# Three-layer graph network on 100,000 nodes: rank gathers three tiles behind the source rows, node tiles spread evenly, six PSUM banks for the node tiles of the last layer

## The chip, the cores and the metric

One core of one Trainium2 chip runs the whole program. The metric is the device time of one execution in microseconds (us). A profiled execution also has a span, from its first to its last instruction, which is a little shorter than its own time.

## What is computed

A graph of 100,000 nodes with 128 features each and 25,000 edges, sorted by destination, goes through one convolution, then three attention layers, with a layer norm after each of the two parts. Cut to what matters:

```python
m = jnp.concatenate([h[src], w], axis=1)                 # convolution
tmp = relu(m @ W1.T + b1)
h_N = segment_sum(tmp, dst, num_segments=100000)
x = layernorm(x + relu(jnp.concatenate([h, h_N], axis=1) @ W2.T))
for l in range(3):                                       # attention
    q, k, v, skip = h @ Wq + bq, h @ Wk + bk, h @ Wv + bv, h @ Ws + bs
    logits = sum(q[dst] * k[src], axis=-1) / sqrt(128)
    alpha = softmax of logits over the edges of one destination
    h = segment_sum(alpha[:, None] * v[src], dst) + skip  # relu after layers 0 and 1
x = layernorm(x + h)
```

Both `src` and `dst` are given as indices below 100,000. Only nodes that are some edge's destination get more than the skip path.

## The kernel before

**Two kinds of work.** *Node tiles* are the dense part, for all nodes: 196 tiles of 512 nodes, each through transposes, the products with W2 and the three Ws, and two layer norms, as if the node had no incoming edge. *Edge tiles* are the sparse part: 49 tiles (`NT`) of 512 edges. The rows of nodes that have edges are computed by the edge tiles and scattered over the node tiles' output at the end.

**Stages.** The program is a row of stages, and each is written once per engine (SyncE as `sync`, GpSimd as POOL, TensorE as PE, ScalarE as ACT, VectorE as DVE) and unrolled. Each is a software pipeline: step i works on edge tile i, i-1, i-2 and so on in its different parts. The source stage (`src_step`) gathers the edges' source rows, the destination stage (`dst_step`) the destination rows; then come layers 0, 1 and 2 (`layer_step`) and the out stage (`out_step`). In layers 0 and 1 a `fused` part behind the softmax makes the next layer's input; layer 2's part of that kind is the out stage.

**Node tiles are put between.** A table says in which steps a node tile advances: `src_nodes(i)`, `dst_nodes(i)`, `layer_nodes(l)` and `OUT_STEPS_AT`. In such a step the functions `node_pe`, `node_x`, `node_act`, `node_zy`, `node_sums`, `node_norm` and the like run beside the edge work. They are themselves a pipeline: node step n transposes tile n, multiplies tile n-1 by W2, tile n-4 by Ws of layer 0, n-5 by layer 1 and n-6 by layer 2, so that one step with a node tile holds one tile's worth of work. Before the change 47 such steps lie in the source stage, 49 in the destination stage, 27 each in layers 0 and 1, 36 in layer 2 and 22 in the out stage (the last ten of which only empty the pipeline).

**Banks.** PSUM has 8 banks in this program. The six products of a node step share three, two each: bank 0 takes the transposed x and the product h1, bank 1 the product with W2 (y) and h2, bank 2 the last product (z) and the transposed x1. So in each step L405 (h1) waits until ScalarE has read bank 0, L422 (h2) until VectorE has read y from bank 1, and L414 (the transposes of x1) until VectorE has read z from bank 2. The softmax phases of the layers, one set for each of seven groups of seven edge tiles (`group_of`), also use bank 2.

**Rank gathers.** Meanwhile the source and destination stages find, for each edge's source and destination node, the slot of that node among the sorted destinations. For tile t ScalarE counts chunk heads (L1328), VectorE turns the count into `chunk_i` at the very end of its step t+1 (L1551), POOL gathers the chunks' rows (`rank_rows(t)`, L977, two gathers), and VectorE looks the node up in them at the end of its step t+4 (L1561, `found_rows`). POOL takes its work in the order written. The row gathers of a tile (`edge_rows_in`, L983, four gathers into `er`) wait until the tile four before has left its slot of `er`, which VectorE's read L1635 (source stage) or L1679 (destination stage) ends:

```python
                edge_rows_in(t, x, src_all, g_in)
                if t >= 2:
                    rank_rows(t - 2)
```

PE's part of a source step begins with the transposes of `er` (L1069), and its queue is in order too. The out stage ends with POOL's scatters (L1030), four for each edge tile, in order of tiles; the final rows of a tile are L1886's.

Of the kernel before, what the change touches and what calls it, by code (L numbers as in the profile page):

```python
# [14 lines left out]
J = 4  # L15
# [16 lines left out]
RANK_RING = 3  # L32
# [16 lines left out]
def src_nodes(i):  # L49

    return 0 if 0 <= i < NT and i % 3 == 2 else 1


def dst_nodes(i):

    return 0 if 0 <= i < NT and i % 4 == 3 else 1
# [32 lines left out]
OUT_STEPS_AT = [i for i in range(4, NT + B_LAST) if i % 2 == 0]  # L89
# [12 lines left out]
def gnn_program(nc, x, xsrc_idx, xdst_idx, slot_ids, dst_pad, wT, w1a, w1b, w2a, w2b,  # L102
                wqT, wkT, bq, wv, bv, ws, bs, bs_col, which_part, out):
    ctx = ExitStack()
    with ctx:
# [227 lines left out]

        def node_load(sp, i, u, on):
# [20 lines left out]
        def node_pe(pe, i, u, on, between=None, z_free=None):  # L355
            if on(0):
                t, k = i, u % 4
                pe.wait_ge(x_in[k], slot_count(0, t, k, 4))
                if on(5):
                    pe.wait_ge(act_h1T, count(0, i - 5))  # L360
                elif on(1):
                    pe.wait_ge(act_xT, count(0, i - 1))
                for j in range(J):
                    mm = nc.tensor.transpose(bank[0][:, j * P:(j + 1) * P], xr[:, k, j, :], ident[:, :])  # L364
                mm.then_inc(pe_xT, 1)
            def h3():
                if on(6):
# [3 lines left out]
                    if on(7) and not on(4):  # L371
# [3 lines left out]
                    nc.tensor.matmul(bank[2][:, :].rearrange("p (j f) -> p j f", j=J), parts[:, :],  # L375
                                     bias_rows(LAST_AT, D, J), start=True, stop=False)
                    for j in range(J):
                        mm = nc.tensor.matmul(bank[2][:, j * P:(j + 1) * P], h2T[:, k, j * P:(j + 1) * P], ws_s[:, 2, :],  # L378
# [3 lines left out]
            def y():  # L382
                if on(1):
# [4 lines left out]
                    elif on(2):  # L388
                        pe.wait_ge(dve_node, step_at(i - 1, Y_STEP))
                    for j in range(J):  # L390
                        mm = nc.tensor.matmul(bank[1][:, j * P:(j + 1) * P], xT[:, k, j * P:(j + 1) * P], w2a_s[:, :],  # L391
# [7 lines left out]
            if on(4):  # L399
                t, k = i - 4, u % 2  # L400
                pe.wait_ge(act_x1T, count(0, t))
                pe.wait_ge(act_xT, count(0, min(i, DENSE_TILES - 1) if isinstance(i, int) else i))
                if on(5) and not on(0):
                    pe.wait_ge(act_h1T, count(0, t - 1))
                nc.tensor.matmul(bank[0][:, :], ws_s[:, 0, :], x1T[:, k, :], start=True, stop=True).then_inc(pe_h1, 1)  # L405
            if on(3):
                t, k = i - 3, (u - 3) % 4
                pe.wait_ge(dve_node, step_at(t + 2, X1_STEP))
                if on(6):
# [3 lines left out]
                for j in range(J):  # L413
                    mm = nc.tensor.transpose(bank[2][:, j * P:(j + 1) * P], x1[:, k, j, :], ident[:, :])  # L414
# [1535 lines left out]
```

## Time and profile before

| | |
|---|---|
| three runs | 2528.76, 2535.58, 2538.13 us; median 2535.58 |
| profiled execution: its own time | 2539.02 us |
| profiled execution: its span | 2537.2 us |
| granted TensorE clock, mean over the span | 0.941 |
| PE busy | 2142.4 us, 84% of the span |
| DVE busy | 2004.2 us, 79% |
| ACT busy | 1740.8 us, 69% |
| POOL busy | 1332.7 us, 53% |
| DMA traffic | 422.65 MB, mean 167 GB/s |

A share of busy time is a mean over six stages with different limits. An engine's instructions run in the order written, each with waits on semaphores of other engines and of DMA transfers. A row of waits says for how long an engine stood before a line, and what ended it.

### The profile page before, as it was taken

How to read it: one execution, taken by the hardware profiler on the slowest of the kernel's cores; microseconds unless marked ns; L12 is line 12 of the kernel's file. 1: busy time of each engine (PE TensorE's matmuls, PEld its weight loads, DVE VectorE, ACT ScalarE, POOL GpSimd, SP SyncE). 2: the span in 40 equal slices, each digit the busy share in tenths (PEclk: the TensorE clock that was granted, in tenths of full speed). 3: DMA queues.
4: the chain of work that ended last, by engine and by line, in shares of the span. 5: the costliest groups of instructions: out<-in, count | busy, mean ns of one | idle time of the engine just before them, and what ended most of it. 6: DMA issues, size and time to landing. Idle time of an engine off the chain costs nothing. (4 is left out here: it accounts for less than half of the span.)

```text
span 2537.2 us, 52427 instructions
## 1 busy us (share of the span) xinstructions
PE 2142.4 (84%) x14280; PEld 1701.3 (67%) x14280; DVE 2004.2 (79%) x9886; ACT 1740.8 (69%) x3996; POOL 1332.7 (53%) x1381
## 2 busy tenths in 40 slices
PE   5788888888999999989899999899998878588881
PEld 4666666667788778867676657677656656477771
DVE  6555655566899999999889879888868788689992
ACT  2456665566878888877677777677776555378882
POOL 2445444543167777625666225666325656236676
PEclk9888998899999999999999999999999899799996
DMA  8455555555556666535677655677755445456561
GB/s 108 129 154 169 150 162 149 150 169 146 168 173 184 188 187 188 164 120 164 188 226 219 200 161 163 188 224 222 204 159 155 139 139 151 105 171 192 173 210 52
DMA packets 563584, 422.65 MB, mean 167 GB/s; under 512 B 82484, under 2 KB 490464, under 8 KB 563295
## 3 DMA queue, kind: packets, MB, share of 16 engines
q1 hardware_dynamic: 518959, 330.25, 44.8%
q0 software_dynamic: 43904, 88.44, 12.7%
q8 instruction: 120, 1.97, 0.3%
q10 hardware_dynamic: 432, 0.60, 0.2%
q14 instruction: 169, 1.38, 0.2%
HBM read 225.91 MB, written 194.74 MB: 166 GB/s over the span
## 5 line engine op out<-in xcount | busy, mean ns | idle before, releaser
L983 POOL DMA_INDIRECT er<-u,slot_rows x588 | 567.5, 965 | 547.0 <-issue 335.5
L977 POOL DMA_INDIRECT found_rows<-table_d,chunk_i x196 | 189.5, 967 | 348.1 <-DVE chunk_i L1551 302.3
L464 ACT ACTIVATE ob<-zb,fbias,ri 128x128 f32<-128x128 f32 x784 | 320.7, 482 | 4.5 <-DMA out_rows<-ob 4.5
L1030 POOL DMA_INDIRECT out_rows<-hT,logit_c x196 | 195.3, 997 | 149.2 <-issue 145.8
L983 POOL DMA_INDIRECT er<-in_x,dst_all x196 | 191.7, 978 | 83.5 <-issue 61.4
L730 DVE SCALAR_TENSOR_TENSOR g1T<-bseg,g1T,bank 128x128 f32<-128x128 uint8 x567 | 196.4, 346 | 45.7 <-PE bank L1248 25.9
L556 DVE TENSOR_SCALAR x<-yb,mv,ri 128x128 f32<-128x128 f32 x784 | 223.2, 356 | 0.0
L430 ACT ACTIVATE xT<-bank 128x512 f32<-128x512 f32 x196 | 116.3, 593 | 154.5 <-PE bank L364 154.1
L983 POOL DMA_INDIRECT er<-in_x,src_all x196 | 186.1, 950 | 67.5 <-issue 58.8
L378 PEld LDWEIGHTS bank<-ws_s,h2T 128*128 128x128 f32 x1568 | 212.2, 196 | 8.8
L391 PE MATMUL bank<-w2a_s,xT 128*128 128x128 f32 x1568 | 211.6, 279 | 0.7 <-DVE ri L537 0.7
L378 PE MATMUL bank<-ws_s,h2T 128*128 128x128 f32 x1568 | 211.5, 279 | 0.0
L517 DVE TENSOR_TENSOR zb<-bank,x 128x512 f32<-128x512 f32 x196 | 135.0, 689 | 96.3 <-PE bank L378 58.4
L422 PE MATMUL bank<-h1T,ws_s 128*128 128x512 f32 x392 | 203.9, 602 | 0.0
L405 PE MATMUL bank<-x1T,ws_s 128*128 128x512 f32 x392 | 201.7, 596 | 0.0
L391 PEld LDWEIGHTS bank<-w2a_s,xT 128*128 128x128 f32 x1568 | 195.3, 196 | 0.9 <-ACT xT L430 0.9
L414 PEld LDWEIGHTS bank<-ident,x 128*128 128x128 f32 x784 | 96.0, 141 | 130.3 <-issue 73.8
L442 ACT ACTIVATE h1T<-bank,bscol_s 128x512 f32<-128x512 f32 x196 | 132.9, 678 | 67.9 <-PE bank L405 66.4
L1234 PE MATMUL bank<-a_s,hT 128*128 128x129 f32 x1176 | 173.0, 293 | 0.0
L477 DVE BATCH_NORM_STATS2 stat<-zb 128x6 f32<-128x128 f32 x784 | 169.4, 278 | 0.0
L477 DVE BATCH_NORM_STATS2 stat<-yb 128x6 f32<-128x128 f32 x784 | 167.7, 276 | 0.1
L1314 ACT ACTIVATE hr<-hr,zcol,alpha_c 128x128 f32<-128x128 f32 x392 | 160.3, 481 | 9.0 <-DVE alpha_c L1803 8.6
(251 smaller groups left out, 5570.2 us busy)
## 6 DMA issues: line engine op xcount, KB each, us to landing
xr<-in_x SPq DMA_DIRECT2D x196, 256.0 KB
u<-e SPq DMA_DIRECT2D x196, 256.0 KB, 3.1
out_rows<-ob SPq DMA_DIRECT2D x196, 256.0 KB
hs_d<-er SPq DMA_DIRECT2D x147, 256.0 KB, 2.6
u<-r SPq DMA_DIRECT2D x98, 256.0 KB
hr<-hs_d SPq DMA_DIRECT2D x98, 256.0 KB, 3.5
bseg<-seg_d SPq DMA_DIRECT2D x147, 128.0 KB, 4.0
msg_d<-mrow SPq DMA_DIRECT2D x49, 256.0 KB, 2.5
```

The lines of the kernel that those rows point to most:

```text
L378: mm = nc.tensor.matmul(bank[2][:, j * P:(j + 1) * P], h2T[:, k, j * P:(j + 1) * P], ws_s[:, 2, :], start=False, stop=j == J - 1)
L391: mm = nc.tensor.matmul(bank[1][:, j * P:(j + 1) * P], xT[:, k, j * P:(j + 1) * P], w2a_s[:, :], start=True, stop=True)
L405: nc.tensor.matmul(bank[0][:, :], ws_s[:, 0, :], x1T[:, k, :], start=True, stop=True).then_inc(pe_h1, 1)
L422: nc.tensor.matmul(bank[1][:, :], ws_s[:, 1, :], h1T[:, k, :], start=True, stop=True).then_inc(pe_h2, 1)
L464: op = nc.scalar.activation(ob[:, k, j, :], zb[:, u % 4, j, :], ACT.Identity, scale=ri[:, u % 4, 0, j:j + 1], bias=fbias[:, u % 4, j:j + 1])
L477: op = nc.vector.bn_stats(st[:, j, :], src[:, j, :])
L556: op = nc.vector.tensor_scalar(x1[:, (u - 2) % 4, j, :], yb[:, u % 2, j, :], mv[:, r, 1, j, 0:1], ri[:, (u - 7) % 4, 1, j:j + 1], ALU.subt ...
L730: nc.vector.scalar_tensor_tensor(g1T[:, k, j * P:(j + 1) * P], segs[:, j, 1, :], before, ps[:, j * P:(j + 1) * P], ALU.mult, ALU.add).then ...
L977: gp.indirect_dma_start(found_rows[:, k, j, :], None, table_d, bass.IndirectOffsetOnAxis(chunk_i[:, c], 0)).then_inc(rank_in[k], 16)
L983: gp.indirect_dma_start(er[:, t % 4, j, 0:D], None, rows, bass.IndirectOffsetOnAxis(ids[:, t * J + j:t * J + j + 1], 0)).then_inc(done[t % ...
L1030: gp.indirect_dma_start(out, bass.IndirectOffsetOnAxis(scat_all[:, t * J + j:t * J + j + 1], 0), hT[:, t * T + j * P:t * T + (j + 1) * P], ...
L1234: mm = nc.tensor.matmul(ps[j // 2][:, j % 2, :], hT[:, t * T + j * P:t * T + (j + 1) * P], a_s[:, l, :], start=False, stop=j % 2 == 1)
```

## The change

1. `rank_rows` for a tile stands three tiles behind the row gathers instead of two, in both gather stages (`RANK_LAG = 3`); the ring of `found_rows` stays at three.
2. The tables of node tiles: 43 steps with one in the source stage (was 47), 45 in the destination stage (49), 25 each in layers 0 and 1 (27), 48 in layer 2 (36), and 22 in the out stage, as before, but from step 4 to 36 instead of 4 to 46. The steps without a node tile are steps 1 and 3 of each five (was one of three) in the source stage, one of three (was one of four) in the destination stage, one of six (was one of three) in layer 2. Layers 0 and 1 lose those of steps 9 and 11.
3. In layer 2 the six products of a node step have banks 0, 1, 2, 5, 6 and 7, one each (`APART`). The waits for shared banks go; each product waits for the read of its own bank in the step before. A softmax phase now waits for VectorE's read of z of the node step before it, in place of ScalarE's read of x1.

```diff
-RANK_RING = 3
+RANK_RING, RANK_LAG = 3, 3
...
 def src_nodes(i):
 
+    return 0 if 0 <= i < NT and i % 5 in (1, 3) else 1
+
+
+def dst_nodes(i):
+
     return 0 if 0 <= i < NT and i % 3 == 2 else 1
-
-
-def dst_nodes(i):
-
-    return 0 if 0 <= i < NT and i % 4 == 3 else 1
...
     if l < LAYERS - 1:
-        return [i for i in range(FIRST, NT) if i < 12 or i % 7 in (3, 6)]
-    return [i for i in range(FIRST, NT - 2) if i < 0 or i % 3 != 2]
+        return [i for i in range(FIRST, NT) if i < 9 or i % 7 in (3, 6)]
+    return [i for i in range(FIRST, NT + 8) if (i < NT - 1 and i % 6 != 5) or i in (NT, NT + 1, NT + 3, NT + 5, NT + 7)]
...
-OUT_STEPS_AT = [i for i in range(4, NT + B_LAST) if i % 2 == 0]
+OUT_STEPS_AT = [i for i in range(4, NT + B_LAST) if i % 3 != 2]
...
+        SHARED, APART = (0, 1, 2, 0, 1, 2), (0, 1, 2, 5, 6, 7)
...
-        def node_pe(pe, i, u, on, between=None, z_free=None):
+        def node_pe(pe, i, u, on, between=None, z_free=None, banks=SHARED):
+            b_x, b_y, b_z, b_h1, b_h2, b_t = (bank[k] for k in banks)
+            apart = banks != SHARED
...
                 pe.wait_ge(act_x1T, count(0, t))
-                pe.wait_ge(act_xT, count(0, min(i, DENSE_TILES - 1) if isinstance(i, int) else i))
-                if on(5) and not on(0):
+                if not apart:
+                    pe.wait_ge(act_xT, count(0, min(i, DENSE_TILES - 1)))
+                if on(5) and (apart or not on(0)):
                     pe.wait_ge(act_h1T, count(0, t - 1))
...
-                if on(6):
+                if on(6) and not apart:
                     pe.wait_ge(dve_node, step_at(i, Z_STEP))
                 elif on(4):
                     pe.wait_ge(act_x1T, count(0, i - 4))
...
-                pe.wait_ge(dve_node, step_at(min(i, DENSE_TILES) if isinstance(i, int) else i, Y_STEP))
-                if on(6) and not on(1):
+                if not apart:
+                    pe.wait_ge(dve_node, step_at(min(i, DENSE_TILES), Y_STEP))
+                if on(6) and (apart or not on(1)):
                     pe.wait_ge(act_h2T, count(0, t - 1))
...
                 edge_rows_in(t, x, src_all, g_in)
-                if t >= 2:
-                    rank_rows(t - 2)
+                if t >= RANK_LAG:
+                    rank_rows(t - RANK_LAG)
...
                 edge_rows_in(t, x, dst_all, tg_in)
-                rank_rows(NT + t - 2)
-            rank_rows(2 * NT - 2)
-            rank_rows(2 * NT - 1)
+                rank_rows(NT + t - RANK_LAG)
+            for r in range(2 * NT - RANK_LAG, 2 * NT):
+                rank_rows(r)
...
                         held = max([k for k in nodes_at if k < i], default=None)
-                        if held is not None:
+                        if held is not None and fused:
                             pe.wait_ge(act_x1T, count(0, min(nodes_at[held] - 3, DENSE_TILES - 1)))
+                        elif held is not None:
+                            pe.wait_ge(dve_node, step_at(nodes_at[held], Z_STEP))
```

**POOL, the beginning of the source stage.** `er` rows are the four row gathers of a tile, `found_rows` rows the two rank gathers; S_pe0 and S_dve0 free a slot of `er`. Before:

```order
L983 DMA er<-in_x,src_all 128x128 [waits s_src,s_id]
L983 DMA er<-in_x,src_all 128x128 x11
L977 DMA found_rows<-table_d,chunk_i 128x128 [waits s_table,chunk_ready]
L977 DMA found_rows<-table_d,chunk_i 128x128
L983 DMA er<-in_x,src_all 128x128 x4
L977 DMA found_rows<-table_d,chunk_i 128x128 [waits chunk_ready]
L983 DMA er<-in_x,src_all 128x128 [waits S_pe0,S_dve0]
L983 DMA er<-in_x,src_all 128x128 x3
```

And with the change, where the lines of these two are L991 and L985:

```order
L991 DMA er<-in_x,src_all 128x128 [waits s_src,s_id]
L991 DMA er<-in_x,src_all 128x128 x15
L985 DMA found_rows<-table_d,chunk_i 128x128 [waits s_table,chunk_ready]
L985 DMA found_rows<-table_d,chunk_i 128x128
L991 DMA er<-in_x,src_all 128x128 [waits S_pe0,S_dve0]
L991 DMA er<-in_x,src_all 128x128 x3
```

Four tiles of row gathers instead of three stand ahead of the first rank gathers, and each later pair of rank gathers stands behind one more tile of row gathers.

**PE, a node step of layer 2.** The rows are the products of one node step in their order, with the semaphores that each waits on: act_... count ScalarE's reads, dve_node VectorE's steps. Before:

```order
L364 MATMUL bank<-ident,xr 128x128 [waits act_h1T,x_in2]
L375 MATMUL bank<-biases,parts 128x512 [waits act_x1T,act_h2T]
L378 MATMUL bank<-ws_s,h2T 128x128 x4
L391 MATMUL bank<-w2a_s,xT 128x128 [waits act_h2T,act_xT]
L405 MATMUL bank<-x1T,ws_s 128x512 [waits act_xT,act_x1T]
L414 MATMUL bank<-ident,x 128x128 [waits dve_node]
L422 MATMUL bank<-h1T,ws_s 128x512 [waits dve_node,act_h1T]
```

With the change:

```order
L369 MATMUL bank<-ident,xr 128x128 [waits act_xT,act_h1T,x_in2]
L380 MATMUL bank<-biases,parts 128x512 [waits dve_node,act_x1T,act_h2T]
L383 MATMUL bank<-ws_s,h2T 128x128 x4
L396 MATMUL bank<-w2a_s,xT 128x128 [waits dve_node,act_h2T,act_xT]
L411 MATMUL bank<-x1T,ws_s 128x512 [waits act_h1T,act_x1T]
L420 MATMUL bank<-ident,x 128x128 [waits act_x1T,dve_node]
L429 MATMUL bank<-h1T,ws_s 128x512 [waits act_h2T,act_h1T]
```

The order is the same. L411 no longer waits for ScalarE's read of x in the same step, L429 no longer for VectorE, and L420 waits for VectorE's x1 (two node steps older) and no longer for its read of z in the same step; L380 and L396 now wait for VectorE's read of the step before.

## Rows read from the trace of the kernel before

**Rows 1.** Windows: source stage, layer 2, its end, out stage; columns as printed first
```profile
core 0: us, PE busy (x) PEld busy (x) DVE busy (x) ACT busy (x) POOL busy (x), PEclk, DMA share, GB/s
54.00:622.00 568.00, 459.52 (x2934) 372.57 (x2934) 327.05 (x1682) 339.54 (x797) 263.58 (x278) 0.88 0.55 151
...
1911.00:2196.00 285.00, 226.97 (x1542) 179.69 (x1542) 229.19 (x1291) 157.49 (x305) 170.44 (x180) 0.93 0.49 147
2196.00:2233.00 37.00, 15.30 (x92) 13.69 (x93) 17.81 (x55) 11.79 (x28) 0.00 (x0) 0.62 0.46 95
2233.00:2405.00 172.00, 152.33 (x1087) 126.67 (x1085) 167.44 (x785) 146.92 (x375) 103.86 (x104) 1.00 0.58 178
```

**Rows 2.** Waits of the source stage (54 to 622 us): total us, times, longest
```profile
POOL found_rows L977 <- DVE chunk_i L1551: 244.3, 44, 35.3
...
PE bank L1069 <- DMA er<-in_x,src_all: 107.6, 31, 9.9
```

**Rows 3.** Timeline of POOL, DVE and PE, one turn: start us, us, instruction
```profile
379.90 0.16 DVE L1551 TENSOR_SCALAR chunk_i<-chunk_n 128x2 int32<-128x2 f32 x1
380.87 0.94 POOL L977 DMA_INDIRECT found_rows<-table_d,chunk_i  x1 [2.73 <-DVE chunk_i L1551]
...
383.44 0.95 POOL L983 DMA_INDIRECT er<-in_x,src_all  x1 [0.30 <-issue]
...
387.19 0.94 POOL L983 DMA_INDIRECT er<-in_x,src_all  x1 [0.30 <-issue]
...
391.18 0.99 PE L1069 MATMUL bank<-ident,er 128*128 128x128 f32 x4 [4.23 <-DMA er<-in_x,src_all]
...
402.87 0.60 PE L1069 MATMUL bank<-ident,er 128*128 128x128 f32 x4
...
415.16 0.17 DVE L1551 TENSOR_SCALAR chunk_i<-chunk_n 128x2 int32<-128x2 f32 x1
...
415.37 1.12 PE L1069 MATMUL bank<-ident,er 128*128 128x128 f32 x4 [2.39 <-DMA er<-in_x,src_all]
...
423.66 0.16 DVE L1551 TENSOR_SCALAR chunk_i<-chunk_n 128x2 int32<-128x2 f32 x1
```

**Rows 4.** Windows of few steps: source (with, without node tile), layers, destination
```profile
1182.40:1224.60 42.20, 34.95 (x241) 26.36 (x239) 37.47 (x208) 27.85 (x55) 26.07 (x27) 0.95 0.54 164
397.00:406.90 9.90, 9.90 (x74) 8.16 (x73) 8.15 (x43) 8.35 (x20) 0.71 (x1) 1.00 0.50 144
421.10:433.70 12.60, 8.21 (x45) 6.76 (x44) 3.88 (x20) 4.73 (x11) 7.54 (x8) 0.73 0.53 154
1147.70:1176.60 28.90, 28.90 (x207) 23.20 (x206) 27.59 (x161) 20.87 (x46) 17.31 (x18) 1.00 0.59 178
1911.40:1913.90 2.50, 1.45 (x15) 1.49 (x16) 0.90 (x10) 0.00 (x0) 0.00 (x0) 1.00 0.59 171
913.00:944.00 31.00, 28.51 (x218) 25.05 (x217) 29.84 (x158) 26.34 (x71) 23.52 (x25) 1.00 0.65 189
```

**Rows 5.** L1886, the final rows: all 49, then 20 of them; first and last start
```profile
L1886 DVE TENSOR_TENSOR hT<-bank,hr x49: 657/684/692, 2232.6 to 2487.8; 128x512 f32<-128x512 f32 x49
L1886 DVE TENSOR_TENSOR hT<-bank,hr x20: 681/682/684, 2239.5 to 2355.6; 128x512 f32<-128x512 f32 x20
```

**Rows 6.** L1030, the last 85 scatters: first and last start
```profile
L1030 POOL DMA_INDIRECT out_rows<-hT,logit_c x85: 971/972/1392, 2415.2 to 2527.8; - x85
```

**Rows 7.** Timeline of the destination stage, POOL and DVE
```profile
922.62 0.94 POOL L977 DMA_INDIRECT found_rows<-table_d,chunk_i  x1 [0.30 <-issue]
...
924.36 0.32 DVE L1561 SCALAR_TENSOR_TENSOR matched<-found_rows,src_f,place 128x128 bf16<-128x128 f32 x1
```

**Rows 8.** Waits of layer 2 (1911 to 2196 us)
```profile
DVE junk L1812 <- PE bank L1234: 21.8, 12, 2.7
...
PEld bank L414 <- DVE zb L517: 11.1, 10, 1.9
```

**Rows 9.** Landings of the stores of er: in layer 0 (1246 to 1437 us), over the run
```profile
hs_d<-er SPq DMA_DIRECT2D x32, 256.0 KB, 3.1
...
hs_d<-er SPq DMA_DIRECT2D x147, 256.0 KB, 2.6
```

More of the change, by code:

```diff
@@ L360, in node_pe @@
                     pe.wait_ge(act_h1T, count(0, i - 5))
-                elif on(1):
+                if on(1) and (apart or joined or not on(5)):
                     pe.wait_ge(act_xT, count(0, i - 1))
                 for j in range(J):
-                    mm = nc.tensor.transpose(bank[0][:, j * P:(j + 1) * P], xr[:, k, j, :], ident[:, :])
+                    mm = nc.tensor.transpose(b_x[:, j * P:(j + 1) * P], xr[:, k, j, :], ident[:, :])
                 mm.then_inc(pe_xT, 1)
@@ L370, in h3 @@
                     pe.wait_ge(act_x1T, count(0, min(i - 4, DENSE_TILES - 1) if isinstance(i, int) else i - 4))
-                    if on(7) and not on(4):
+                    if on(7) and (apart or joined or not on(4)):
                         pe.wait_ge(dve_node, step_at(i - 1, Z_STEP))
@@ L387, in y @@
                         pe.wait_ge(act_h2T, count(0, i - 6))
-                    elif on(2):
+                    if on(2) and (apart or joined or not on(6)):
                         pe.wait_ge(dve_node, step_at(i - 1, Y_STEP))
                     for j in range(J):
-                        mm = nc.tensor.matmul(bank[1][:, j * P:(j + 1) * P], xT[:, k, j * P:(j + 1) * P], w2a_s[:, :],
+                        mm = nc.tensor.matmul(b_y[:, j * P:(j + 1) * P], xT[:, k, j * P:(j + 1) * P], w2a_s[:, :],
                                               start=True, stop=True)
@@ L401, in node_pe @@
                 pe.wait_ge(act_x1T, count(0, t))
-                pe.wait_ge(act_xT, count(0, min(i, DENSE_TILES - 1) if isinstance(i, int) else i))
-                if on(5) and not on(0):
+                if not apart:
+                    pe.wait_ge(act_xT, count(0, min(i, DENSE_TILES - 1)))
+                if on(5) and (apart or not on(0)):
                     pe.wait_ge(act_h1T, count(0, t - 1))
-                nc.tensor.matmul(bank[0][:, :], ws_s[:, 0, :], x1T[:, k, :], start=True, stop=True).then_inc(pe_h1, 1)
+                nc.tensor.matmul(b_h1[:, :], ws_s[:, 0, :], x1T[:, k, :], start=True, stop=True).then_inc(pe_h1, 1)
             if on(3):
@@ L418, in node_pe @@
                 pe.wait_ge(act_h1T, count(0, t))
-                pe.wait_ge(dve_node, step_at(min(i, DENSE_TILES) if isinstance(i, int) else i, Y_STEP))
-                if on(6) and not on(1):
+                if not apart:
+                    pe.wait_ge(dve_node, step_at(min(i, DENSE_TILES), Y_STEP))
+                if on(6) and (apart or not on(1)):
                     pe.wait_ge(act_h2T, count(0, t - 1))
-                nc.tensor.matmul(bank[1][:, :], ws_s[:, 1, :], h1T[:, k, :], start=True, stop=True).then_inc(pe_h2, 1)
+                nc.tensor.matmul(b_h2[:, :], ws_s[:, 1, :], h1T[:, k, :], start=True, stop=True).then_inc(pe_h2, 1)
         def node_x(act, i, u, on):
@@ L430, in node_x, with node_act @@
                 nc.scalar.activation(xT[:, k, :], bank[0][:, :], ACT.Copy).then_inc(act_xT, 1)
-        def node_act(act, i, u, on):
+        def node_act(act, i, u, on, banks=SHARED):
+            b_h1, b_h2, b_t = (bank[k] for k in banks[3:])
             if on(2) or on(7):
@@ L447, in node_act @@
                     act.wait_ge(pe_h1, count(0, t - 2))
-                nc.scalar.activation(x1T[:, k, :], bank[2][:, :], ACT.Copy).then_inc(act_x1T, 1)
+                nc.scalar.activation(x1T[:, k, :], b_t[:, :], ACT.Copy).then_inc(act_x1T, 1)
             if on(5):
@@ L1264, in layer_step @@
                         nc.tensor.matmul(bank[6][:, :], ws_s[:, l, :], hT[:, t * T:(t + 1) * T], start=True, stop=False)
-                    node_pe(pe, *node, z_free=soft_reads(l, i))
+                    if not fused and i == FIRST:
+                        pe.wait_ge(relu_ready, b0)
+                        pe.wait_ge(b_rows, b0)
+                        pe.wait_ge(b_v[1], 4 * b0)
+                    node_pe(pe, *node, z_free=soft_reads(l, i), banks=SHARED if fused else APART)
                 layer_steps(l, layer_step)
             wait_all(pe, layer_end(LAYERS - 1))
+            pe.wait_ge(act_h1T, count(0, OUT_NODES - 5))
+            pe.wait_ge(act_h2T, count(0, OUT_NODES - 6))
+            pe.wait_ge(act_x1T, count(0, OUT_NODES - 4))
             def out_step(i, u, on, node):
@@ L1446, in layer_step @@
                     node_x(act, *node)
-                    node_act(act, *node)
+                    node_act(act, *node, banks=SHARED if fused else APART)
                 layer_steps(l, layer_step)
```

11 lines of the change are left out of this document (6 added, 5 removed).

## The prediction

> **What bounds the kernel now.** I read the time by stretches first (the table of windows), then the waits inside each stretch, then the timeline of one turn. The profiled execution took 2539.0 us, 1.8 outside its span; it stands 3.4 us above the median of the runs shown.
>
> The source stage is the only one that waits for long. Its 48 steps take 568.0 us, PE is busy for 459.5 of them at a granted clock of 0.88 (2.4 GHz, with stretches at 1.2 after it stood), and no other engine for more than 340 [rows 1]. The waits say why: POOL stood 244.3 us before its rank gathers until VectorE's `chunk_i` was there, and PE stood 107.6 us before the transposes of `er` [rows 2]. The turn in the timeline joins the two [rows 3]: `chunk_i` of tile 27 is written at 379.90, the rank gathers of tile 27 follow at 380.87, the four row gathers of tile 30 stand behind them on POOL (383.44 to 388.13), PE takes them at 391.18 after 4.23 us of waiting, begins the next step at 402.87, and VectorE writes `chunk_i` of tile 30 at 415.16. That is a loop of 35.3 us which must go round once in **three** steps, 11.8 us each. It closes because the rank gathers stand two tiles behind the row gathers.
>
> Elsewhere VectorE is full: 29.84 of 31.00 us in four steps of the destination stage [rows 4], 167.4 of 172 in the out stage, but only 229.2 of 285 in layer 2, and 17.8 of 37 in the last softmax phases behind it [rows 1]. At the very end POOL alone is at work: the last result of VectorE starts at 2487.8 [rows 5], the last scatter at 2527.8 [rows 6].
>
> **Price of a node tile.** In layer 0's first steps, each with a node tile, five steps hold 28.90 us of PE and 27.59 of VectorE; a step of layer 2 without one holds 1.45 and 0.90 [rows 4]. So a node tile costs 28.90/5 - 1.45 = **4.33 us of PE** and 27.59/5 - 0.90 = **4.62 us of VectorE**.
>
> **Source stage.** With the lag at three, row gathers of tile t stand behind `chunk_i` of tile t-4: the same loop has four steps. From `chunk_i` to PE's start it takes 11.3 us [rows 3]. Then comes one PE step, and from the next step's start to `chunk_i` 12.3 us with a node tile in that step (402.87 to 415.16), or 8.3 without (415.37 to 423.66) [rows 3]. A step with a node tile takes 9.90 us, all of it PE [rows 4]. One without has 9.90 - 4.33 = 5.6 us of PE as the lower bound; the upper is 8.21, PE's busy time in such a step at clock 0.73, which at full clock is 6.0 [rows 4]; I take 6.1. Under the new table (steps 1 and 3 of each five without) four steps in a row last at least 32.0 us, and 35.8 where two node steps touch. The loop needs 11.3 + 9.9 + 8.3 = 29.5, or 11.3 + 6.1 + 12.3 = 29.7, or, where they touch, 33.5. It fits with 2.3 us to spare, so **PE's own work is next**: 28 x 9.9 + 20 x 6.1 = 399, with some 3% for what does not fit, 410. POOL issues every 1.25 us (383.44 to 387.19 for three) [rows 3], 7.5 for the six of a step, below 410/48 = 8.5. Term: **-158**; ends -168 (399) and -90 (every step at 9.9). The clock's part is in it: PE gets 1.00 where it does not stand.
>
> **Destination stage.** Four node tiles fewer are 18.5 us of VectorE, but POOL needs 7.5 us a step and a little for its own waits, say 7.7, while the stage already runs at 31.0/4 = 7.75. So little comes of it. The rank gathers are now issued one tile later: the last gather of the place where tile 27's will stand is issued at 922.62, ends at 923.56, and VectorE looks up tile 27's rows at 924.36 [rows 7], 0.8 us later. Landing took 3.1 us in the turn above, so VectorE will wait up to 2 us in some steps. The new loop, from freed `er` over four row gathers (5.0), two rank gathers (2.5), landing (3.0), the lookup and the next step's start up to the read that frees `er` (some 4.2, an estimate), is 14.7 us for two steps, 7.3 each, under POOL's pace. Term: **-3**; ends -18 and +25.
>
> **Layers 0 and 1.** Steps 8 to 14 take 42.2 us with five node tiles [rows 4]; with three, 42.2 - 9.2 = 33, but their 28 gathers need 35. Term: **-7 each**, -14; ends -18 and -6.
>
> **Layer 2.** Before step 2 there is one node tile less, -4.6. In the window of 285 us, 39 node tiles stand instead of 30: VectorE's work becomes 229.2 + 9 x 4.62 = 271. The six banks remove PE's waits for VectorE's and ScalarE's reads of the same step (11.1 us of weight loads before L414), and what makes VectorE wait for PE (21.8 us before L1812) shrinks as PE gets ahead [rows 8]. No row shows six banks. Ends: 271, VectorE without a gap, and 271 + 56 = 327, today's idle time kept. Layer 0's dense steps, 27.59 of 28.90 us, 95%, are nearest: 285, and I add 4 for softmax phases in steps without a node tile. Term +4. Behind it, steps 50, 52, 54 and 56 put four tiles, 18.5 us of VectorE, into 37 us of which it works 17.8 [rows 1]. The phases go in single file, so most is added: **+13**, ends 0 and +18.5. Layer 2 in all +12.
>
> **Out stage.** The same 22 node tiles, earlier. Today's pace is 116.1/19 = 6.11 us a step [rows 5]; two node tiles in three steps add 4.62/6, 6.88 a step. Scatters cannot catch up: 84 of them took 112.6 us, 5.4 per tile [rows 6]. The last node tile is at step 36, after which VectorE is faster than the scatters. From the first final tile, 206 us to step 37, 3 to the scatter of tile 31, 18 tiles x 5.3 = 95, tail 8 (2528.8 to 2537.2): 312 against 304.6 today (2232.6 to 2537.2). Term: **+8**; ends 0 and +15.
>
> Sum: -158 - 3 - 14 + 12 + 8 = -155. From 2539.0 that is 2384; the median being lower, I say **2383**.
>
> **What speaks against it.** The source stage must move in 410 us what it moves in 568: its DMA share of 0.55 becomes some 0.75. Stores of `er` landed in 3.1 us where layer 0 runs at 0.75, and in 2.6 over the whole run [rows 9]: 0.5 us more, inside the 2.3 to spare. The Trainium skill ("DMA: Bandwidth & Descriptors", Latency and other measured facts) puts HBM access at 0.2 us on average and 2 us at high load; by that, up to 1.8 us more, the source stage would still fit, and the destination stage would lose some 25 us: about 2408.
>
> **The rivals.**
> - *Banks to the floor* (0.10): VectorE has no gaps in layer 2's window, 271 instead of 289: 2365. For it speaks that PE no longer depends on VectorE's reads of the same step. The rule for it is in the Trainium skill ("Perfetto Trace Analysis", Matmuls): rotate independent matmul groups through different banks, so that reading one overlaps the next. Against it: softmax phases wait whatever the bank.
> - *Banks without use* (0.15): the 56 us of idle time stay, 327: 2421. For it speaks that most of PE's waits there come from the softmax and from L1812, which the banks leave as they are.
> - *Later landing* (0.12): with landing L, the destination loop is (11.7 + L)/2 a step and the source loop (30.5 + L)/4. At L = 5.5 that is 8.6 and 9.0: +44 and +22, 2449.
> - *The order is not the cause* (0.04): row gathers come too late for another reason (slots of `er`); only four node tiles are saved, -17 in place of -158: 2524. Against it: POOL's wait ends with `chunk_i`, which VectorE writes last in its step, and the slot is freed by the read `ey` in the middle of the same step.
> - *Rank rows late, slower than before* (0.04): the same landing decides, in VectorE's lookup. Against my forecast the destination stage loses 48 x (11.7 + L)/2 - 370 = 24L - 89 and the source stage 48 x (30.5 + L)/4 - 410 = 12L - 44; the gain of 155 is used up at L = 8 us; at 11 it is +175 and +88, 2646. Against it: 3 us seen.
>
> **The numbers.** My forecast gets 0.55. Its own spread (source 400 to 430, layer 2 to both sides) is 2350 to 2415; with two of the rivals the range becomes 2345 to 2455. A measurement can tell about 0.5% (13 us) from no change: faster 0.92 (forecast, both bank rivals, later landing), within 0.04 (the order), slower 0.04.
>
> **What would show it.** Right: PE's wait before the transposes of `er` under 15 us, granted clock near 1.00, node steps of 9.9 us; the destination stage within 368 to 375 us with POOL issuing without pause; layer 2's window near 289 us; last scatter some 40 us or more behind VectorE's last result. Wrong: PE still stands for `er`; VectorE stands before the lookup L1561 in each destination step; layer 2 above 310.

## The result, and the profile after

The changed kernel takes **2407.47 us** (median of 8 runs, 2401.73 to 2416.24), the kernel before, timed in turn with it, 2534.54. The ratio is 0.950 [0.948, 0.952]: 127 us less. The forecast was 2383, 24 us too low, in a range of 2345 to 2455; the profiled execution took 2401.35, with a span of 2399.6. That is 6 us below its median, and the profiled execution of before lay 4 us above its own, so the two spans differ by 137.6 us and not by 127.

The windows of the profile after, in the order of the program: source stage, one step with and one without a node tile, entry of the destination stage, destination stage, layer 2, its end, out stage, tail.

```profile
core 0: us, PE busy (x) PEld busy (x) DVE busy (x) ACT busy (x) POOL busy (x), PEclk, DMA share, GB/s
53.00:439.00 386.00, 380.32 (x2817) 319.17 (x2817) 310.02 (x1585) 311.64 (x762) 258.46 (x272) 1.00 0.79 215
264.60:274.60 10.00, 10.00 (x76) 8.21 (x75) 8.98 (x54) 8.39 (x22) 7.07 (x8) 1.00 0.69 195
274.60:279.90 5.30, 5.30 (x43) 4.73 (x42) 3.47 (x10) 4.25 (x11) 4.08 (x5) 1.00 0.64 196
439.00:532.00 93.00, 87.75 (x561) 67.57 (x560) 77.73 (x388) 71.93 (x162) 22.93 (x24) 0.98 0.55 166
532.00:900.00 368.00, 330.91 (x2462) 286.82 (x2461) 339.83 (x1787) 298.13 (x805) 267.04 (x276) 1.00 0.59 176
1715.00:2027.00 312.00, 260.14 (x1803) 206.73 (x1801) 268.89 (x1492) 195.04 (x387) 170.67 (x180) 0.95 0.49 149
2027.00:2087.00 60.00, 39.77 (x203) 32.02 (x202) 36.55 (x160) 32.99 (x68) 0.00 (x0) 0.77 0.39 91
2087.00:2344.00 257.00, 220.11 (x1594) 188.99 (x1592) 245.23 (x1133) 217.24 (x561) 158.07 (x159) 0.98 0.59 180
2344.00:2399.00 55.00, 0.00 (x0) 0.00 (x0) 2.07 (x13) 5.05 (x14) 35.96 (x37) 0.50 0.13 39
```

Beside [rows 1]: the source stage fell from 568 to 386 us, PE is now busy for all but 6 of them, and its granted clock rose from 0.88 to 1.00 of 2.4 GHz. Layer 2 went the other way, from 285 to 312, and its end from 37 to 60. In layer 2 VectorE has 269 us of work, and stands idle for 43; before it had 229 and stood for 56.

The waits of the source stage, the two lines that answer to [rows 2], then one of the destination stage (engine, line waited at, releaser: total us, times, longest):

```profile
POOL found_rows L985 <- DVE chunk_i L1569: 60.0, 25, 23.7
...
PE bank L1077 <- DMA er<-in_x,src_all: 0.7, 2, 0.4
...
DVE matched L1579 <- DMA found_rows<-table_d,chunk_i: 25.4, 15, 3.0
```

PE's wait of 107.6 us for `er` is gone, and POOL's for `chunk_i` fell from 244.3 to 60.0, 23.7 of it in one piece. The timeline of a turn, which answers to [rows 3], has PE's first transpose of a step, then VectorE and POOL:

```profile
150.41 0.60 PE L1077 MATMUL bank<-ident,er 128*128 128x128 f32 x4
160.36 0.60 PE L1077 MATMUL bank<-ident,er 128*128 128x128 f32 x4
170.32 0.60 PE L1077 MATMUL bank<-ident,er 128*128 128x128 f32 x4
175.67 0.60 PE L1077 MATMUL bank<-ident,er 128*128 128x128 f32 x4
...
162.73 0.16 DVE L1569 TENSOR_SCALAR chunk_i<-chunk_n 128x2 int32<-128x2 f32 x1
172.66 0.16 DVE L1569 TENSOR_SCALAR chunk_i<-chunk_n 128x2 int32<-128x2 f32 x1
...
163.71 0.96 POOL L985 DMA_INDIRECT found_rows<-table_d,chunk_i  x1 [0.30 <-issue]
...
173.64 0.98 POOL L985 DMA_INDIRECT found_rows<-table_d,chunk_i  x1 [2.73 <-DVE chunk_i L1569]
```

`chunk_i` is written at 162.73 and POOL, just done with the row gathers in front, takes it at 163.71 without having stood. Ten us later it stood 2.73 us for the next, and PE began its steps on time all the same: the slack is used by POOL, not by PE. Steps last 9.95 and 5.35 us. With 28 of one sort and 20 of the other, 28 x 10.0 + 20 x 5.3 = 386.

The end of the program, answering to [rows 5, 6]: final rows (all, then the first 20), and the last 139 scatters.

```profile
L1904 DVE TENSOR_TENSOR hT<-bank,hr x49: 656/684/693, 2087.1 to 2343.7; 128x512 f32<-128x512 f32 x49
...
L1904 DVE TENSOR_TENSOR hT<-bank,hr x20: 679/681/692, 2094.0 to 2222.2; 128x512 f32<-128x512 f32 x20
...
L1038 POOL DMA_INDIRECT out_rows<-hT,logit_c x139: 969/972/1470, 2200.0 to 2390.1; - x139
```

The out stage takes 2399.6 - 2087.1 = 312.5 us from its first final tile to the end of the span, where it took 304.6. Its first steps go at 128.2/19 = 6.75 us.

Stage by stage, each from the first to the last of VectorE's instruction that stands once in its steps:

| us | before | after | difference | term of the prediction |
|---|---|---|---|---|
| source stage | 567.8 | 385.7 | -182.1 | -158 |
| into the destination stage | 88.3 | 92.7 | +4.4 | 0 |
| destination stage | 372.5 | 368.2 | -4.3 | -3 |
| layers 0 and 1 | 579.0 | 571.6 | -7.4 | -14 |
| into layer 2 | 92.7 | 87.4 | -5.3 | -4.6 |
| layer 2, steps 2 to 50 | 284.1 | 312.4 | **+28.3** | +4 |
| end of layer 2 | 37.1 | 59.6 | **+22.5** | +13 |
| out stage and tail | 304.6 | 312.5 | +7.9 | +8 |

Three more places (the start and the gaps around layer 0) make -1.6 together; the sum is -137.6, the difference of the two spans. The source stage brought 24 us more than forecast, and the window and the end of layer 2 took back 51 us where 17 were forecast.

### The profile page after: what moved, and what is told of

Read it like the earlier page. It is cut to its first block and busy times, and to the rows that moved or that the text cites. A ratio compares the mean times of both kernels' runs of the same rounds, so it can differ in the third digit from the quotient of the medians.

```text
span 2399.6 us, 52473 instructions
## 1 busy us (share of the span) xinstructions
PE 2091.0 (87%) x14280; PEld 1667.9 (70%) x14280; DVE 2006.5 (84%) x9886; ACT 1737.0 (72%) x4000; POOL 1327.8 (55%) x1381
## 5 line engine op out<-in xcount | busy, mean ns | idle before, releaser
L991 POOL DMA_INDIRECT er<-u,slot_rows x588 | 566.2, 963 | 557.7 <-issue 330.7
L985 POOL DMA_INDIRECT found_rows<-table_d,chunk_i x196 | 187.7, 957 | 161.7 <-DVE chunk_i L1569 108.6
L991 POOL DMA_INDIRECT er<-in_x,dst_all x196 | 189.7, 968 | 90.1 <-issue 76.7
L991 POOL DMA_INDIRECT er<-in_x,src_all x196 | 187.5, 957 | 67.7 <-issue 54.2
L396 PE MATMUL bank<-w2a_s,xT 128*128 128x128 f32 x1568 | 214.3, 281 | 0.4 <-DVE ri L545 0.4
L429 PE MATMUL bank<-h1T,ws_s 128*128 128x512 f32 x392 | 204.8, 604 | 0.0
L411 PE MATMUL bank<-x1T,ws_s 128*128 128x512 f32 x392 | 203.1, 600 | 0.0
L396 PEld LDWEIGHTS bank<-w2a_s,xT 128*128 128x128 f32 x1568 | 197.8, 198 | 0.7 <-issue 0.7
L420 PEld LDWEIGHTS bank<-ident,x 128*128 128x128 f32 x784 | 96.1, 142 | 128.1 <-issue 78.0
```

Of the source, the lines that this page charges most:

```text
L396: mm = nc.tensor.matmul(b_y[:, j * P:(j + 1) * P], xT[:, k, j * P:(j + 1) * P], w2a_s[:, :], start=True, stop=True)
L411: nc.tensor.matmul(b_h1[:, :], ws_s[:, 0, :], x1T[:, k, :], start=True, stop=True).then_inc(pe_h1, 1)
L429: nc.tensor.matmul(b_h2[:, :], ws_s[:, 1, :], h1T[:, k, :], start=True, stop=True).then_inc(pe_h2, 1)
L985: gp.indirect_dma_start(found_rows[:, k, j, :], None, table_d, bass.IndirectOffsetOnAxis(chunk_i[:, c], 0)).then_inc(rank_in[k], 16)
L991: gp.indirect_dma_start(er[:, t % 4, j, 0:D], None, rows, bass.IndirectOffsetOnAxis(ids[:, t * J + j:t * J + j + 1], 0)).then_inc(done[t % ...
```

## Experiments

The theory after this reading: the lag alone removes the waits of the source stage; the tables shorten the source stage and lengthen layer 2 by more; the six banks do little, since the waits that are left in layer 2 come from the softmax. Its rivals: that the banks brought something, or cost something; that the tables were needed for the source stage. Each ratio is to the kernel before, timed in turn with the experiment on one chip. The texts put on record before a run call the runs e1 to e10; the headings give these names. Stages are compared as in the table above, one profile for each kernel.

**The lag undone, all else kept** (e1).

```diff
-RANK_RING, RANK_LAG = 3, 3
+RANK_RING, RANK_LAG = 3, 2
```

> The changed kernel with the rank gathers two tiles behind again; node tables and banks as changed. Theory (the order on POOL closes the loop of 35 us over three steps): source stage back to some 11.5 us a step, 550 us instead of 386, the wait for er back near 100 us, total about 2407 + 165 = 2570. Rival (the new table of node tiles did it): source stage stays near 390 us, total 2410 to 2430.

Measured 2565.19 us, ratio 1.0135 [1.0108, 1.0162]: **30 us slower than before**. The source stage's window, and its waits:

```profile
55.00:611.00 556.00, 429.01 (x2813) 350.18 (x2812) 309.26 (x1585) 322.21 (x761) 263.47 (x278) 0.87 0.57 150
```

```profile
POOL found_rows L985 <- DVE chunk_i L1569: 242.9, 36, 30.4
...
PE bank L1077 <- DMA er<-in_x,src_all: 126.7, 27, 8.7
```

Four node tiles fewer and more even steps leave the source stage at 556 us, 12 less than before; both waits are back, and the clock is 0.87. The loop over three steps bounds it, not the work.

**The lag alone**, in the kernel before (e5).

```diff
-                if t >= 2:
-                    rank_rows(t - 2)
+                if t >= RANK_LAG:
+                    rank_rows(t - RANK_LAG)
```

> The kernel before with only the rank gathers three tiles behind. Theory (the banks change nothing, as in e2): same as e3, 2381 to 2391, the whole gain and 20 us more than the full change. Rival (the six banks slow layer 2 a little at its old table: 291.5 us in e3 against 284.1 before): total 2377 to 2381, layer 2 at 284.

Measured 2377.20 us, ratio 0.9382 [0.9366, 0.9397]: 159 us less than before and 30 less than the full change. The windows are the source stage, layer 2 and its end:

```profile
54.70:460.40 405.70, 398.05 (x2932) 332.59 (x2930) 326.89 (x1681) 327.27 (x797) 258.24 (x272) 1.00 0.78 210
1746.00:2033.00 287.00, 229.27 (x1542) 180.82 (x1542) 229.16 (x1286) 157.42 (x305) 171.21 (x180) 0.92 0.50 145
2033.00:2070.00 37.00, 15.42 (x91) 13.71 (x92) 18.14 (x57) 11.69 (x28) 0.00 (x0) 0.57 0.44 95
```

One edit gives the whole gain: the source stage goes to 405.7 with its old table, PE at work for 398, and layer 2 stays near what it was (286.8 against 284.1). With and without the lag, the tables and banks together cost about 30 us. The total was expected at 2381 to 2391, as with six banks, and missed that; it lies in the range of the rival by which six banks cost something at this table (2377 to 2381).

**The tables of before, with lag and six banks** (e3). The four tables are put back; the rest is the changed kernel.

> The changed kernel (lag three, six banks) with the node tables of before: 47, 49, 27, 27, 36 and 22 steps. Theory (a step with a node tile costs 4.7 us in the source stage, next to nothing in the destination stage, and over 4 in layer 2): source 32 x 10.0 + 16 x 5.35 = 406 (+20), destination +4, layers 0 and 1 with their ends +13, layer 2 284 (-28) and its end 37 (-22), out stage -8: total about 2386, below the changed kernel. Rival (the even spread is needed by the longer loop): source stage at 430 or more, total 2410 to 2440.

Measured 2386.13 us, ratio 0.9423 [0.9404, 0.9441], 21 us less than the full change. The source stage is 22 longer (407.8), but layer 2's window (291.5) is 21 shorter, its end (36.6) 23 shorter, and the tail behind the last final tile 11.4 shorter. So the tables account for 21 of the 30 us. The other 9 lie between this kernel and the lag alone, which differ in banks only; 4.7 of them are in layer 2 (291.5 against 286.8), the others lie in pieces of 1 to 2 us over stages whose products have the same banks in both. In layer 2 the two traces differ by 2.6 us in steps 8 and 29, which hold no node tile, and by 2.5 in steps with a granted clock below 1.00; the other steps are alike. What makes these 9 us was not tested and stays open.

**Three banks, with lag and new tables** (e2). `node_pe` and `node_act` get the shared banks in layer 2, and a softmax phase waits for ScalarE's read of x1 as before.

```diff
-                    node_pe(pe, *node, z_free=soft_reads(l, i), banks=SHARED if fused else APART)
+                    node_pe(pe, *node, z_free=soft_reads(l, i))
...
-                    node_act(act, *node, banks=SHARED if fused else APART)
+                    node_act(act, *node)
```

> The changed kernel with three shared banks in layer 2. Theory (the banks are of little use, since z still shares bank 2 with the softmax): layer 2 from step 2 to 50 within 312 to 320 us, total 2405 to 2415. Rival (the banks carry the 48 node tiles): layer 2 at 330 us or more, total above 2425.

Measured 2405.45 us, ratio 0.9489 [0.9464, 0.9515], the changed kernel's own time within its interval. Layer 2's window is 312.9 against 312.4. PE and the weight loads wait again for reads of the same step, here for VectorE's read of z:

```profile
PEld bank L420 <- DVE zb L525: 18.2, 13, 2.1
...
DVE zb L525 <- issue: 14.6, 20, 1.4
DVE junk L1828 <- PE bank L1242: 11.2, 7, 2.5
...
PE bank L420 <- DVE zb L525: 7.7, 8, 1.3
```

and it costs nothing at this table: VectorE's own waits, those before z (`zb`) and `junk`, are nearly the same in the changed kernel (14.6 and 11.9 us, below). The six banks removed waits of an engine that was not the one waited for last.

**The softmax in a bank of its own** (e6). What waits were left to VectorE? In the changed kernel's layer 2:

```profile
PEld bank L380 <- issue: 27.8, 15, 3.3
...
DVE zb L525 <- issue: 14.6, 20, 1.2
DVE junk L1830 <- PE bank L1244: 11.9, 7, 2.7
...
PE bank L380 <- DVE lane_a L1816: 9.0, 3, 3.1
...
PE bank L380 <- DVE lane_e L1793: 7.5, 5, 2.0
PE bank L380 <- DVE row_x L1805: 7.0, 4, 2.0
```

L380 is the first product of z, in bank 2, and `lane_a`, `lane_e` and `row_x` are the softmax's: with six banks for the node tile, z still shares its bank with the softmax, and waits for the softmax's reads (`z_free`). The test moves the softmax of layer 2 to bank 5; for that, h1 goes back to the bank of x. Both waits between the two go, z's for the softmax and the softmax's for VectorE's read of z; the test does not tell them apart.

```diff
-        SHARED, APART = (0, 1, 2, 0, 1, 2), (0, 1, 2, 5, 6, 7)
+        SHARED, APART = (0, 1, 2, 0, 1, 2), (0, 1, 2, 0, 6, 7)
...
-                        nc.tensor.transpose(bank[2][:, 0:P], lane_a[:, :], ident[:, :]).then_inc(soft_pe, 1)
+                        nc.tensor.transpose((bank[2] if fused else bank[5])[:, 0:P], lane_a[:, :], ident[:, :]).then_inc(soft_pe, 1)
...
-                    node_pe(pe, *node, z_free=soft_reads(l, i), banks=SHARED if fused else APART)
+                    node_pe(pe, *node, z_free=soft_reads(l, i) if fused else None, banks=SHARED if fused else APART)
```

> The changed kernel with the softmax of layer 2 in bank 5, away from z in bank 2; x and h1 share bank 0 again. Theory (a step of layer 2 is bound by PE in the light softmax phases, 6.2 us busy of 6.6, and by VectorE in the heavy ones, 7.2 to 8.0 of 7.4 to 8.3; no bank levels this out): window of layer 2 at 308 to 314 us, total 2400 to 2410. Rival (z waits in bank 2 behind the softmax, and VectorE for z): window 290 to 300, total 2385 to 2395.

Measured 2393.09 us, ratio 0.9441 [0.9426, 0.9457], 14 us less than the changed kernel. This is what the rival expected (2385 to 2395); the theory on record, that no bank levels the phases out, missed. The window of layer 2, and what is left of the waits above:

```profile
1715.70:2016.00 300.30, 262.58 (x1805) 211.78 (x1804) 266.57 (x1496) 194.45 (x388) 170.54 (x180) 0.92 0.52 155
```

```profile
DVE junk L1828 <- PE bank L1242: 14.7, 9, 2.7
...
DVE zb L525 <- issue: 7.7, 6, 2.0
...
PE bank L380 <- ACT h2T L462: 0.6, 3, 0.2
```

L380 waits for no softmax read any more, and VectorE's wait for z is halved. Sorted by softmax phase (there are seven, one a step), the mean node step of layer 2 in us, with VectorE's share of it:

| phase | changed kernel: step | VectorE busy | softmax apart: step |
|---|---|---|---|
| 3 | 6.59 | 5.56 | 5.58 |
| 4 | 8.07 | 7.60 | 7.87 |
| 5 | 6.46 | 5.56 | 5.78 |
| 8 | 6.75 | 5.73 | 6.35 |
| 9 | 7.48 | 6.56 | 7.02 |

VectorE is nearly full in the heavy phase 4 and idle for about 1 us in the light ones; with the shared bank go 0.4 to 1.0 us of the light ones (3, 5, 8 and 9).

**Lag two in the destination stage alone** (e4). The 25.4 us of `found_rows` waits are VectorE's. One pair of rank gathers more ahead of the stage makes the lag two in it:

```diff
+            rank_rows(NT - RANK_LAG)
             for t in range(NT):
...
-                rank_rows(NT + t - RANK_LAG)
+                rank_rows(NT + t - RANK_LAG + 1)
```

> The changed kernel with lag three in the source stage and two in the destination stage (one pair of rank gathers moved ahead of the first destination rows). Theory (POOL's 7.5 us of gathers a step bound the destination stage, VectorE's 25 us of waits for found_rows are slack): the waits go, the stage stays at 366 to 370 us, total within 0.3% of 2407. Rival (those waits are on the path): stage about 345 us, total about 2382.

Measured 2405.22 us, ratio 0.9494 [0.9478, 0.9511]. The waits for `found_rows` are gone and the stage is 361.2 us instead of 368.2, 7.5 a step: six gathers at 1.25 us, POOL's floor. The stage was expected at 366 to 370 and missed that. The total is 2.3 us less, within the intervals, as expected; so these 7 us are seen in the stage alone.

**Fewer node tiles in layer 2** (e7). Eight of them are taken out, four from its window and four from its end, and go back to the destination stage and to layers 0 and 1.

```diff
-    return 0 if 0 <= i < NT and i % 3 == 2 else 1
+    return 0 if 0 <= i < NT and i % 4 == 3 else 1
...
-        return [i for i in range(FIRST, NT) if i < 9 or i % 7 in (3, 6)]
-    return [i for i in range(FIRST, NT + 8) if (i < NT - 1 and i % 6 != 5) or i in (NT, NT + 1, NT + 3, NT + 5, NT + 7)]
+        return [i for i in range(FIRST, NT) if i < 12 or i % 7 in (3, 6)]
+    return [i for i in range(FIRST, NT - 1) if i % 6 != 5 and i not in (9, 21, 33)]
```

> The changed kernel with eight node tiles moved out of layer 2 (48 to 40 steps, its last four steps among them): four back to the destination stage (45 to 49), two each to layers 0 and 1 (25 to 27). Theory (prices from e3: four in the destination stage 7 us, four in layers 0 and 1 together 8, against some 15 and 22 in layer 2 and at its end): total 2380 to 2390. Rival (a node tile costs its 4.6 us of VectorE wherever it stands): no change, 2403 to 2411.

Measured 2378.75 us, ratio 0.9387 [0.9371, 0.9403], 29 us less than the changed kernel, a little more than the 2380 to 2390 that were expected. Layer 2's window is 298.3 (-14.1 for four tiles), its end 36.5 (-23.0 for four); the destination stage is 374.3 (+6.1), layers 0 and 1 are +1.7 and +4.6. **A node tile costs 5.8 us in layer 2's end, 3.5 in its window, and some 1 to 2 where it was taken from.** Over all twelve profiles that price is 1.2 in the destination stage at lag three, 1.5 in layer 0 and 1.9 in layer 1.

**Versions made of these.** First the last tables with lag two in the destination stage and three banks (e8); then the same with the softmax in a bank of its own (e9); then the latter with the tables of before (e10).

> e7 with lag three only in the source stage and three banks. Theory (the destination stage then loses its waits for found_rows, 7 us in e4): 2372 to 2383, below all others. Rival (as e4 and e2 in total time: no difference from e7).

> e8's node tables (43, 49, 27, 27, 40, 22) and lag three only in the source stage, with the softmax of layer 2 in bank 5 as in e6. Theory (z behind the softmax in bank 2 costs about 1 us in each light phase step, whatever the table): layer 2's window at 284 to 290 instead of 295, total 2357 to 2367, the fastest so far. Rival (e6's gain came only from moving the late four tiles' chain, which is gone here): 2372 to 2378.

> The node tables of before (47, 49, 27, 27, 36, 22) with lag three only in the source stage and the softmax of layer 2 in bank 5. Theory (once z is free of the softmax a node tile costs about the same in the source stage, 4.65 us, as in layer 2): within 0.3% of e9. Rival (the even spread is worth something by itself): slower than e9 by 10 us or more.

| | median us | ratio | layer 2, steps 2 to 50 |
|---|---|---|---|
| three banks | 2374.21 | 0.9365 [0.9347, 0.9383] | 295.4 |
| softmax apart | **2365.64** | 0.9327 [0.9309, 0.9345] | 292.9 |
| softmax apart, tables of before | 2375.51 | 0.9374 [0.9357, 0.9391] | 283.3 |

The second is 1.7% faster than the changed kernel and the best seen. Its total is as expected, but layer 2's window is not: 292.9 where at most 290 was expected. Of the 8.6 us between the first two, only 2.5 lie in this window; the others lie in pieces of 1 to 2 us over stages that are the same in both, and no run explains them. The third missed its expectation: it is 9.9 us (0.4%) slower than the second, at the edge of what the rival said. The windows of layer 2, first three banks, then softmax apart:

```profile
1727.20:2022.60 295.40, 245.20 (x1683) 190.32 (x1681) 250.78 (x1400) 178.06 (x350) 171.16 (x180) 0.96 0.50 149
```

```profile
1722.00:2015.00 293.00, 249.18 (x1683) 201.76 (x1681) 249.30 (x1402) 176.75 (x350) 170.59 (x180) 0.90 0.51 151
```

The separate bank saved 12 us with 39 node tiles in the window, and 2.5 with 35. The steps of phases 3, 5 and 8 are shorter again (6.36 to 6.03, 6.42 to 5.88, 7.17 to 6.40 us), but those of phase 4 are longer (7.80 to 8.05), and the granted clock is 0.90 instead of 0.96. The traces say where the gain went. Take only node steps in which the granted clock is 1.00; their median in us, over the kernels with z and the softmax in one bank and over the three with the softmax apart (e6, e9, e10):

| phase | one bank | apart |
|---|---|---|
| 3 and 5 | 6.35 | 5.36 |
| 4 | 7.78 | 7.73 |
| 6 | 7.40 | 7.37 |
| 7 | 8.25 | 8.25 |
| 8 | 6.54 | 5.54 |
| 9 | 7.31 | 6.70 |

At such a clock the bank is worth 1.0 us in each step of phases 3, 5 and 8 and 0.6 in phase 9, whatever the table. Steps without a node tile taken likewise, the 48 steps would sum to 304 and 286 us with 39 node tiles, and to 288 and 273 with 35: an estimate from these medians. What the windows last beyond it, 8 and 15 us, then 7 and 20, lies almost wholly in steps with a lower granted clock: mostly steps without a node tile, in which PE stands, and the node step behind each. Two steps of e9 with a node tile, both in phase 5; the first stands behind a step without one:

```profile
1814.45:1822.35 7.90, 7.90 (x48) 6.61 (x47) 5.66 (x32) 6.66 (x11) 4.32 (x6) 0.80 0.44 137
1862.30:1867.70 5.40, 5.40 (x40) 4.26 (x39) 5.40 (x33) 4.70 (x10) 2.96 (x4) 1.00 0.64 188
```

So by this sum the bank gave 18 and 15 us, and steps at a lower clock took back 6 and 13. Why the clock falls further with the softmax apart is **open**. With the tables of before, the source stage is 405.1 instead of 385.1, layer 2's window 9.6 shorter and the tail 11 shorter: the new tables as a whole are worth 10 us once layer 2 is not overfilled.

## Why the prediction came out so

**What bound the kernel: right.** The two waits were one loop over three steps, and one more tile of lag opened it. Undone alone, all of the gain is lost (ratio 1.0135); alone, it gives 159 us. The rival in which the order is not the cause falls with that.

**The total: close in part by luck.** The source stage brought 24 us more than its term, and layer 2 took 34 us more than its own (24 in its window, 9.5 in its end); the two misses cancel in part. Nor did the prediction ask what the new tables cost: with the lag alone the kernel is 30 us faster than with the full change.

**Source stage: right in mechanism, 24 us more.** Forecast -158, measured -182. A node step was put at 9.9 and took 10.0. A step without a node tile was put at 6.1, from 5.6 by subtraction and 6.0 from one at a clock of 0.73; it took 5.3, below the lower bound that I had called one. That bound subtracted a node tile's price in layer 0 (4.33); here it is 10.0 - 5.3 = 4.7. This makes 20 x 0.8 = 16 us, and the 3% for what does not fit (11) was not needed: PE's work was next, without gaps. The 2.3 us of slack held.

**Destination stage: right.** Forecast 368 to 375 and -3, measured 368.2 and -4.3. VectorE stands before its lookup in 15 steps, by up to 3.0 us (I had said up to 2), and that is all of the distance to POOL's floor, as lag two alone showed. The net hides two terms: at lag two the stage took 372.5, 372.4, 370.7 and 370.8 us with 49 node tiles (before, e8, e9, e10) and 359.6 and 361.2 with 45 (e1, e4), so four fewer gave 11 us, and lag three took back about 9 (368.2, 371.2 and 369.3 in the changed kernel, e2 and e6, where this stage is the same). The entry of the stage took 4.4 us more, for which I had no term; e2 and e6 took 89.1 in it, not 92.7, so most of this is no effect of the change.

**Later landing: fell.** Its price needed 5.5 us. In the 15 lookups that VectorE waited for, the rows were there 1.6 to 3.4 us after their last gather had been issued; the longest:

```profile
770.70 0.94 POOL L985 DMA_INDIRECT found_rows<-table_d,chunk_i  x1 [0.30 <-issue]
...
775.00 0.35 DVE L1579 SCALAR_TENSOR_TENSOR matched<-found_rows,src_f,place 128x128 bf16<-128x128 f32 x1 [3.04 <-DMA found_rows<-table_d,chunk_i]
```

Stores of the source stage landed as before while the DMA share rose from 0.55 to 0.79; the first row is of before, the second of after:

```profile
msg_d<-mrow SPq DMA_DIRECT2D x48, 256.0 KB, 2.5
```

```profile
msg_d<-mrow SPq DMA_DIRECT2D x48, 256.0 KB, 2.6
```

With it falls the rival that was slower than before. Its 22 us for the source stage were also too many: by the prediction's own 2.3 us of slack, a landing of 5.5 us costs that stage next to nothing. The Trainium skill ("DMA: Bandwidth & Descriptors", Latency and other measured facts) has HBM access rise from 0.2 us to 2 us at high load; at 215 GB/s of this core alone, the stores above landed 0.1 us later. The 2408 us that I had worked out from that figure lie beside the measured 2407 by luck: they put 25 us into the destination stage, which got shorter.

**Layers 0 and 1: half.** Forecast -7 each, measured -1.8 and -5.6. Over the twelve profiles, five with 25 node tiles in each of these layers and seven with 27, layer 0 took 284.6 to 288.6 and 288.0 to 291.5 us, layer 1 283.3 to 286.5 and 287.3 to 290.3. So a node tile taken out there gave 1.5 and 1.9 us in the mean, not the 3.5 that I took.

**Layer 2's window: this step failed.** Forecast 285 to 289, measured 312.4, beyond the 310 that I had named as the sign. The work was right: VectorE 271 forecast, 268.9 measured. The idle time was not: 18 us forecast, 43 measured. The 18 were 14 for steps as in layer 0's dense ones, 95% busy but without any softmax, and 4 for the softmax phases in steps without a node tile. The trace has 25 us in the 39 steps with a node tile and 18 in the nine without. Both terms failed, by 11 and by 14 us. The first is z's wait for the softmax's reads in bank 2, which I had no term for: with the softmax in a bank of its own (e6) the idle time of the 39 steps is 15, close to my 14. The second is not changed by any bank (19 in e6): a step without a node tile takes 2.5 to 6.0 us, of which VectorE works 0.9 to 3.6, so it is 2 us of waiting each. By the medians above, 5 and 3 us of the two lie in steps with a lower clock. My rival *banks without use* was right on the mechanism: three banks or six, 312.9 or 312.4, and what was left came from the softmax. Its price, the 56 us of idle time kept, was too high by 13, and with the better source stage the total stayed under its 2421.

I had cited the Trainium skill ("Perfetto Trace Analysis", Matmuls), which has independent matmul groups rotate through the banks, for the rival in which VectorE has no gaps. In these runs what it brings depends on whose reader is waited for: six banks in place of three brought 0.5 us in the window, z apart from the softmax 12, or 2.5 at a later table, where the clock was lower.

**Layer 2's end: mis-sized.** Forecast +13, upper end 18.5, measured +22.5, more than VectorE's own work for the four tiles. The end before had 17.8 us of work and 19 of idle time for VectorE; now it has 36.6 and 23. So nothing of the four tiles went into the gaps: their 18.7 us of work came on top, and 4 us of waiting with it. The waits of VectorE at the end, first before (2196 to 2233 us), then after (2027 to 2087 us):

```profile
DVE sel L717 <- DMA bseg<-seg_d: 12.8, 4, 5.8
```

```profile
DVE sel L725 <- DMA bseg<-seg_d: 12.8, 4, 5.2
DVE zb L525 <- PE bank L383: 4.6, 3, 2.5
DVE yb L533 <- PE bank L396: 1.8, 2, 1.0
```

The long wait, for the data of the out stage's selection `sel`, is as long as before; those for z and y, 6.4 us in all, come with the node tiles (1.0 before). I had said that the phases go in single file, so that most is added; all of it was. Why the gaps take none of the work was not tried; that four tiles taken out remove 23.0 us was.

**Out stage: right**, 312.5 forecast as 312, with steps of 6.75 (6.88) and the last scatter 46 us behind the last final row.

**The sum.** By its own figure of 3.4 us between profile and median, 2384 makes 2381 and not 2383; nothing hangs on this.

## What to carry to other kernels

Where two engines feed each other through a queue in order, count the steps that the loop spans and divide: one more tile of lag was worth more here than every change of the tables and banks. When work is moved out of a full stage, take its price in the receiving stage from steps of the same kind: here steps with and without a node tile had to be counted apart, and a busy share from steps without a softmax missed the wait that the softmax brings. Give a product its own bank only after asking who waits for the reader: six banks for three were worth 0.5 us, one bank between z and the softmax 12 us, and 2.5 where slower steps took the rest back.

## What the runs showed of the hardware

- **POOL's pace did not change with traffic.** Indirect gathers of 128 rows were issued every 1.25 us (0.94 and 0.30 of issue) at a DMA share of 0.79 as at 0.55, and 7.5 us for the six of a step were the floor of the destination stage (361.2 us for 48 steps).
- **The clock followed the waits.** With PE standing for 107.6 us the source stage had 0.88; with 0.7 us it had 1.00; with the lag undone, 0.87 again.
- **In layer 2 the clock was low behind PE's gaps, and such steps were longer.** In e9, with a node tile in phase 5, a step behind one without a node tile took 7.90 us at 0.80, another 5.40 at 1.00, with PE busy throughout both.
- **A freer PE can get a lower clock.** In layer 2, at the same node tiles, it had 0.96 with three banks and 0.90 with the softmax apart, though less waiting was on its path. By the sum above, steps below 1.00 then cost 20 us in place of 7; why is open.
